# An attention stage's zero fills, input load and group loads, moved between engines and blocks

**Profiler page.** The page is one execution under the profiler, slowest core; times in us unless marked ns, Lnnn a source line. Parts: engine busy times, 40 slices in busy tenths (PEclk is TensorE's granted clock), DMA queues, the critical chain, the costliest instruction groups (busy, mean ns, idle before and its releaser), DMA issues. The chain is left out here.

```text
span 1687.8 us, 26397 instructions
## 1 busy us (share of the span) xinstructions
PE 1514.8 (90%) x8338; PEld 1206.9 (72%) x8338; DVE 1360.0 (81%) x2220; ACT 982.4 (58%) x1690; POOL 522.8 (31%) x485
## 2 busy tenths in 40 slices
PE   4289999977799786999999999999999999787997
PEld 3145556546688554888888888888888888665886
DVE  6287777636798835999999999999999999766886
ACT  2045555554355344777777777777777777443553
POOL 4402211122354432233332233332233330013543
PEclk9599999997999987999999999999999999888999
DMA  3600100000344364343223343223343223003374
GB/s 108 183 1 22 36 20 20 1 20 11 61 88 89 79 238 106 76 88 83 54 50 86 76 87 80 56 51 79 83 87 77 56 54 75 20 10 70 78 84 60
DMA packets 81001, 113.82 MB, mean 67 GB/s; under 512 B 6834, under 2 KB 59058, under 8 KB 80819
## 3 DMA queue, kind: packets, MB, share of 16 engines
q1 hardware_dynamic: 80082, 109.98, 29.1%
q10 hardware_dynamic: 864, 3.15, 0.6%
HBM read 46.86 MB, written 15.86 MB: 37 GB/s over the span
## 5 line engine op out<-in xcount | busy, mean ns | idle before, releaser
L242 ACT ACTIVATE ab_PTh<-PS 128x512 fp32r<-128x512 f32 x512 | 278.7, 596 | 213.5 <-PE PS L196 213.5
L248 DVE TENSOR_TENSOR ab_PTl<-PS,ab_PTh 128x512 fp32r<-128x512 f32 x512 | 329.4, 685 | 30.1 <-ACT ab_PTh L242 19.6
L222 DVE TENSOR_REDUCE ab_nmax<-PS 128x1 f32<-128x1024 f32 x256 | 311.0, 1215 | 30.7 <-PE PS L184 30.7
L228 ACT ACTIVATE ab_probs<-PS,ab_nmax 128x1024 f32<-128x1024 f32 x256 | 286.7, 1120 | 2.6 <-DVE ab_nmax L222 2.6
L196 PE MATMUL PS<-ident,ab_probs 128*128 128x128 f32 x2048 | 266.5, 273 | 0.1
L196 PEld LDWEIGHTS PS<-ident,ab_probs 128*128 128x128 f32 x2048 | 237.6, 141 | 27.9 <-issue 1.1
L182 PE MATMUL PS<-ab_K,ab_QS 128*128 128x512 f32 x512 | 224.0, 438 | 13.3 <-PEq L1130 12.4
L659 DVE TENSOR_REDUCE pa_NMP<-PS 128x4 f32<-128x512 f32 x288 | 176.4, 683 | 64.9 <-PE PS L539 64.2
L184 PE MATMUL PS<-ab_K,ab_QS 128*128 128x512 f32 x512 | 202.3, 395 | 0.0
L213 PE MATMUL PS<-ab_PTl,ab_V 128*128 128x512 f32 x512 | 201.9, 394 | 0.0
L213 PE MATMUL PS<-ab_PTh,ab_V 128*128 128x512 f32 x512 | 200.5, 392 | 0.8 <-ACT ab_OT L258 0.8
(11 more groups left out here) (188 smaller groups left out, 2668.8 us busy)
## 6 DMA issues: line engine op xcount, KB each, us to landing
e_cw<-cw SPq DMA_DIRECT2D x16, 1024.0 KB, 16.2
ab_K<-ab_rh SPq DMA_DIRECT2D x64, 256.0 KB, 5.0
ab_K<-ab_T SPq DMA_DIRECT2D x64, 256.0 KB, 5.1
ab_QS<-ab_rh SPq DMA_DIRECT2D x32, 256.0 KB, 3.0
ab_QS<-ab_T SPq DMA_DIRECT2D x32, 256.0 KB, 3.7
ab_VS<-v_b SPq DMA_DIRECT2D x16, 512.0 KB, 4.2
e_raw<-in_f_w SPq DMA_DIRECT2D x20, 384.0 KB, 16.2
v_b<-ab_probs SPq DMA_DIRECT2D x8, 512.0 KB, 2.6
```

What stands on the lines that cost most here:

```text
L222: nc.vector.tensor_reduce(nmax[:, k % 4:k % 4 + 1], src, AX.X, ALU.max, negate=True).then_inc(A.max_ready, 1)
L228: nc.scalar.activation(prob[k % 2][:, 0:w], flat(bank(k))[:, 0:w], ACT.Exp, bias=nmax[:, k % 4:k % 4 + 1], scale=1.0, **kw).then_inc(A.p_r ...
L242: nc.scalar.activation(part(k, PTh, a, b), src(m, a, b), ACT.Copy).then_inc(A.ph_ready, 1)
L248: nc.vector.tensor_tensor(part(k, PTl, a, b), src(m, a, b), part(k, PTh, a, b), ALU.subtract).then_inc(A.pl_ready, 1)
```

**Old kernel.**

| | before |
|---|---|
| median of three runs (lowest to highest) | 1688.87 us (1688.76 to 1691.67) |
| the profiled execution's own time | 1689.69 us |
| its span in the profile | 1687.8 us |
| busy: PE, DVE, ACT, POOL | 1514.8, 1360.0, 982.4, 522.8 us |
| PE busy in 30 to 45 us of the span | 15.0 of 15 us |
| PE busy in 50 to 75 us | 0.0 of 25 us |
| PE busy in 120 to 130 us | 10.0 of 10 us |

**Computes.**

```python
x = x + attn_a(layernorm(x))    # 16 heads of 8, rotary, causal softmax
x = x + ffn(layernorm(x))       # 8 experts, top 2, and 2 shared ones
x = x + attn_b(layernorm(x))    # 16 heads of 64, rotary, no mask
x = x + ffn(layernorm(x))

def attn_a(x):                  # per batch b
    q, k = rope(x @ W_q), rope(x @ W_k);  v = x @ W_v
    scores = where(causal, -inf, q @ k.T / sqrt(128))
    return softmax(scores) @ v @ W_o
```

**Change tried.** X is loaded in four parts inside the layernorm's block instead of in a block of its own, and the identity is made there too. The fills are spread: POOL clears `NM`, `one`, `KZ[0]` and `NMP`, DVE the three `QB` and `KZ[1]` ahead of its statistics, ACT `KZ[2]` ahead of its square root, half of `Va` behind it and the other half at the start of the next block. The rows of ones go out in the layernorm's block. In the rotary block SP stores batch 0 and loads group 0 only; the stores of batch 1 (before on ACT's queue) and the loads of groups 1 and 2 are issued by SP at the start of the attention's block. The low and high tiles of q and k now lie where `PT` comes to lie, so ACT keeps its wait for the stores, and DVE loses it. Weights and tables have a semaphore each.

```diff
--- before.py
+++ after.py
@@ -63,7 +63,7 @@
         self.wait()
 
 
-def layernorm_transposed(nc, tag, X, xh, xl, ident, PS, meanwhile=None, nrm=None):
+def layernorm_transposed(nc, tag, X, xh, xl, ident, PS, meanwhile=None, nrm=None, ahead=None):
 
 
 
@@ -79,6 +79,7 @@
         block = c.enter_context(nc.Block())
         if meanwhile:
             meanwhile(block)
+        ahead = ahead or {}
 
         def low(dve, g):
             dve.wait_ge(hi_ready, g + 1)
@@ -89,7 +90,11 @@
             ch = Chain(dve, dve_done)
             dif, mean, var, root, half, rstd, t = (st[:, i, :] for i in range(7))
             tt, ts = nc.vector.tensor_tensor, nc.vector.tensor_scalar
+            if "vector" in ahead:
+                ahead["vector"](dve)
             for a in range(NT):
+                if "arrived" in ahead:
+                    ahead["arrived"](dve, a)
                 ch.step(nc.vector.bn_stats(bn[:, a, :], X[:, a, :]))
             ch.wait()
             me, ve, mo, vo = (bn[:, :, i] for i in (1, 2, 4, 5))
@@ -118,14 +123,20 @@
 
         @block.scalar
         def _(act):
+            if "scalar" in ahead:
+                ahead["scalar"](act)
             act.wait_ge(var_ready, 1)
             nc.scalar.activation(st[:, 3, :], st[:, 2, :], ACT.Sqrt).then_inc(root_ready, 1)
+            if "scalar_then" in ahead:
+                ahead["scalar_then"](act)
             for g in range(4):
                 act.wait_ge(tr_ready, g + 1)
                 nc.scalar.activation(xh[:, g * C:(g + 1) * C], PS[:, g, :], ACT.Copy).then_inc(hi_ready, 1)
 
         @block.tensor
         def _(pe):
+            if "tensor" in ahead:
+                ahead["tensor"](pe)
             for g in range(4):
                 for a in range(4):
                     pe.wait_ge(norm_ready, 4 * g + a + 1)
@@ -314,8 +325,10 @@
         Wo = sb("Wo", [P, P], f32)
         mask = sb("mask", [P, P], f32)
         mask4 = sb("mask4", [P, 2, C], f32r)
-        wide_ld, wo_ld, one_ld, split, v_ready, filled = (
-            sem(n) for n in ("wide_ld", "wo_ld", "one_ld", "split", "v_ready", "filled"))
+        w_ld, tab_ld, wo_ld, one_ld, split, v_ready, filled, dve_filled, act_filled, qk_done = (
+            sem(n) for n in ("w_ld", "tab_ld", "wo_ld", "one_ld", "split", "v_ready", "filled", "dve_filled",
+                             "act_filled", "qk_done"))
+        x_ld = [sem(f"x_ld{g}") for g in range(4)]
         qk_st = [sem(f"qk_st{b}") for b in range(B)]
         kq_ld = [sem(f"kq_ld{i}") for i in range(3)]
 
@@ -330,6 +343,9 @@
         with ExitStack() as c:
             sb = lambda n, s, t: c.enter_context(nc.sbuf_tensor(f"pa_{n}", s, t))
             sem = lambda n: c.enter_context(nc.semaphore(f"pa_{n}"))
+            qkh = sb("qkh", [P, 2, N], f32r)
+            qkl = sb("qkl", [P, 2, N], f32r)
+            one = sb("one", [P, S], f32r)
             W = sb("W", [P, 5, P], f32)
             Wh = sb("Wh", [P, 5, P], f32r)
             Wl = sb("Wl", [P, 5, P], f32r)
@@ -338,36 +354,72 @@
             def prepare(block):
                 @block.sync
                 def _(sp):
-                    sp.dma_start(W[:, :, :], d["a_w"].rearrange("k e f -> e k f")).then_inc(wide_ld, 16)
-                    sp.dma_start(tab[:, :, :], d["a_tab"].rearrange("k f s -> f k s")).then_inc(wide_ld, 16)
+                    x_dram = d["x"].rearrange("b (t p) e -> p (b t) e", p=P)
+                    for g in range(4):
+                        sp.dma_start(X[:, 4 * g:4 * g + 4, :], x_dram[:, 4 * g:4 * g + 4, :]).then_inc(x_ld[g], 16)
+                    sp.dma_start(W[:, :, :], d["a_w"].rearrange("k e f -> e k f")).then_inc(w_ld, 16)
+                    sp.dma_start(tab[:, :, :], d["a_tab"].rearrange("k f s -> f k s")).then_inc(tab_ld, 16)
                     sp.dma_start(Wo[:, :], d["a_wo"]).then_inc(wo_ld, 16)
+                    sp.wait_ge(filled, 5)
+                    sp.wait_ge(dve_filled, 4)
+                    sp.wait_ge(act_filled, HG)
+                    for G in range(3):
+                        for i in range(HG):
+                            r = slice(GR * i + MR, GR * i + MR + 1)
+                            sp.dma_start(words(KZ[G][r, i, :]), words(one[r, :])).then_inc(one_ld, 16)
 
                 @block.gpsimd
                 def _(pool):
+                    nc.gpsimd.memset(ident[:, :], 0.0).then_inc(filled, 1)
+                    pool.wait_ge(filled, 1)
+                    nc.gpsimd.affine_select(out=ident[:, :], in_=ident[:, :], compare_op=ALU.not_equal, fill=1.0,
+                                            base=0, pattern=[[-1, P]], channel_multiplier=1).then_inc(filled, 1)
+                    nc.gpsimd.memset(NM[:, :, :], 0.0).then_inc(filled, 1)
+                    nc.gpsimd.memset(one[:, :].bitcast(f32), 1.0).then_inc(filled, 1)
+                    nc.gpsimd.memset(KZ[0][:, :, :].bitcast(f32), 0.0).then_inc(filled, 1)
+                    for i in range(2):
+                        nc.gpsimd.memset(NMP[i][:, :, :, :], BIG).then_inc(filled, 1)
                     nc.gpsimd.memset(mask[:, :], 0.0).then_inc(filled, 1)
-                    pool.wait_ge(filled, 1)
+                    pool.wait_ge(filled, 8)
                     nc.gpsimd.affine_select(out=mask[:, :], in_=mask[:, :], compare_op=ALU.is_ge, fill=MASKED,
                                             base=0, pattern=[[-1, P]], channel_multiplier=1).then_inc(filled, 1)
-                    nc.gpsimd.memset(Va[:, :, :, :], 0.0).then_inc(filled, 1)
-                    pool.wait_ge(wide_ld, 32)
+                    pool.wait_ge(w_ld, 16)
                     nc.gpsimd.tensor_copy(Wh[:, :, :], W[:, :, :]).then_inc(split, 1)
                     pool.wait_ge(split, 1)
                     nc.gpsimd.tensor_tensor(Wl[:, :, :], W[:, :, :], Wh[:, :, :], ALU.subtract).then_inc(split, 1)
-                    pool.wait_ge(filled, 3)
-                    nc.gpsimd.memset(Va[:, :, :, DA:DA + 1], 1.0).then_inc(filled, 1)
                     nc.gpsimd.tensor_copy(mask4[:, 1, 0:P], ident[:, :]).then_inc(filled, 1)
+                    pool.wait_ge(filled, 9)
                     nc.gpsimd.tensor_copy(mask4[:, 0, :].rearrange("p (a q) -> p a q", q=P),
                                           mask[:, :].unsqueeze(1).broadcast_to([P, 4, P])).then_inc(filled, 1)
 
-            layernorm_transposed(nc, "ln1", X, xh, xl, ident, PS, prepare)
-
-            one = sb("one", [P, S], f32r)
-            qkh = sb("qkh", [P, 2, N], f32r)
-            qkl = sb("qkl", [P, 2, N], f32r)
+            def clear_queries(dve):
+                for i in range(3):
+                    nc.vector.memset(QB[i][:, :].bitcast(f32), 0.0).then_inc(dve_filled, 1)
+                nc.vector.memset(KZ[1][:, :, :].bitcast(f32), 0.0).then_inc(dve_filled, 1)
+
+            def arrived(dve, a):
+                if a % 4 == 0:
+                    dve.wait_ge(x_ld[a // 4], 16)
+
+            zero = flat(NM[:, :, :])
+
+            def clear_keys(act):
+                act.wait_ge(filled, 3)
+                for i in range(HG):
+                    nc.scalar.activation(KZ[2][:, i, :], zero, ACT.Copy).then_inc(act_filled, 1)
+
+            def clear_values(act, first):
+                for u in range(first, first + U // 2, 4):
+                    nc.scalar.activation(Va[:, u:u + 4, :, :].rearrange("p u t r -> p (u t r)"), zero,
+                                         ACT.Copy).then_inc(act_filled, 1)
+
+            layernorm_transposed(nc, "ln1", X, xh, xl, ident, PS, prepare, None, {
+                "vector": clear_queries, "arrived": arrived, "scalar": clear_keys,
+                "scalar_then": lambda act: clear_values(act, 0), "tensor": lambda pe: pe.wait_ge(filled, 2)})
+
             T = [(sb(f"Tc{i}", [P, C], f32)[:, :], sb(f"Ts{i}", [P, C], f32)[:, :]) for i in range(3)]
             rot = [sb(f"rot{i}", [P, C], f32)[:, :] for i in range(3)]
-            mm, v_mm, mid, rot_ready, qk_hi, qk_done = (
-                sem(n) for n in ("mm", "v_mm", "mid", "rot_ready", "qk_hi", "qk_done"))
+            mm, v_mm, mid, rot_ready, qk_hi = (sem(n) for n in ("mm", "v_mm", "mid", "rot_ready", "qk_hi"))
             block = c.enter_context(nc.Block())
 
             rounds = [(b, w, t) for b in range(B) for w in range(2) for t in range(2)]
@@ -384,14 +436,9 @@
                 for w in range(2):
                     sp.wait_ge(qk_done, 2 * (w + 1))
                     store(sp, 0, w)
-                sp.wait_ge(filled, 16)
-                for G in range(3):
-                    for i in range(HG):
-                        r = slice(GR * i + MR, GR * i + MR + 1)
-                        sp.dma_start(words(KZ[G][r, i, :]), words(one[r, :])).then_inc(one_ld, 16)
                 sp.wait_ge(qk_st[0], 96)
-                for G in range(3):
-                    load_group(sp, G)
+                sp.wait_ge(one_ld, 192)
+                load_group(sp, 0)
 
             @block.tensor
             def _(pe):
```

(49 more changed lines are left out.)

**Predicted.** The prediction took SP's queue ahead of the attention's block as the bound: 24.4 us there plus 1.5 us in the layernorm make 26 us, from 1688.9 to 1663 us, between 1655 and 1671.

**Effect.** Run time went down by 1.7%.

The changed kernel takes 1660.30 us (median of 4 runs, 1660.00 to 1661.51) against 1688.92 us for the kernel before in the same session: 28.6 us less, a ratio of 0.9833 (95% interval 0.9817 to 0.9849). The forecast was 1663 us.

A forecast was written before the change was run, and what follows sets the result against it.

The forecast's parts named there:

- What bounds: Before the first score matmul: PE stands idle for 33.0 us, until 79.39 us, waiting for SP's queue.
- The sum of the queue: Ahead of the attention's block: group 0 loadable from 49.3 us, 3.2 us issues, 2.5 us landing: 55 us, 24.4 us sooner.
- the layernorm's 1.5 us "on balance": In the layernorm: some 3 us back from a small DVE operation, against DVE's own fills; 1.5 us gained.
- DVE's fills: In the layernorm: DVE first fills 7168 elements per partition, about 6 us, mostly covered by X's transfer.
- Carried to the end: From the attention's block on: it should carry all of the 24.4 us to the end.
- The other side: In the attention's block: batch 1 stores and 16 loads take 35 us, all given back, 1690 us; slower 0.02.

**Why the prediction was right, and one term too small.**

The main cause of the 28.6 us is the order of SP's queue ahead of the attention's block. Before, from batch 0's last store to the first score matmul SP waited for POOL's fills, issued twelve rows of ones and then 24 loads beside batch 1's stores: 36.1 us. After the change it waits for the stores to land and issues eight loads: 12.2 us. Of the 27.7 us by which that matmul moved, these 23.9 are the bulk; the layernorm and the rotary block gave 3.7. Putting both parts of the queue back, with X's load and Va's fill left as changed, brought the kernel from 1660.3 to 1680.6 us.

- **What bounds.** The prediction read PE's 33.0 us of idle time, ended by the opening of the block, as a wait for SP's queue. That held: the idle time is 9.5 us now, and every run moved the first score matmul as its queue moved. There was a second chain under it: POOL's fills also stood ahead of the last four rotary rounds, and DVE's last rotary operation ended at 61.3 us before and at 47.1 after the change. Now it ends only 1.3 us ahead of SP's last issue (48.4 us), so a still shorter queue would soon wait for the rounds.
- **The sum of the queue.** The prediction had 6.0 us for the stores' landing, 3.2 for eight issues and 2.5 for the last landing; measured were 5.6, 3.2 and 3.3. It expected 24.4 us, the trace has 23.9. Within it, putting POOL's fills and the rows of ones back costs 11.2 us, the rows alone 5.7. Putting groups 1 and 2 and batch 1's stores back ahead of the block costs 13.1, of which 4.5 are the loads themselves and 8.6 the stores beside them: an issue on SP took 0.36 us alone and up to 1.8 us then. In the prediction the 24 loads of before are one stretch of 16.3 us; the runs split it. The Trainium skill, "DMA: Bandwidth & Descriptors", section "Issuing engines are not separate DMA queues", says that transfers started from different engines run on the same 16 DMA engines; these issue times agree.
- **The step that failed: the layernorm's 1.5 us "on balance".** It was made of 3 us back from the one small operation that POOL's long zero fill held up, less half of that for DVE's own fills. The first rotary matmul came 4.0 us sooner. The stretch from DVE's first statistic to its first normalised tile shrank from 10.9 to 5.7 us: 3.5 us by that operation (3.65 us, now 0.17), and 1.7 us by two more (0.67 and 1.39 us, now 0.17 each) which the prediction put at nothing. Against it the statistics began 0.7 us later, and 0.4 us were lost behind that tile. The two had been slow beside POOL's split of the weights, as the timeline of the kernel before shows:

```profile
16.08 0.72 POOL L353 CAST pa_Wh<-pa_W 128x640 fp32r<-128x640 f32 x1 [0.98 <-DMA pa_tab<-in_a_tab]
16.16 0.67 DVE L109 TENSOR_TENSOR ln_st<-ln_st 128x16 f32<-128x16 f32 x1
...
16.88 1.54 POOL L355 TENSOR_TENSOR pa_Wl<-pa_W,pa_Wh 128x640 fp32r<-128x640 f32 x1
17.07 1.39 DVE L111 TENSOR_TENSOR ln_st<-ln_st 128x16 f32<-128x16 f32 x1
```

The fill had ended at 15.09 us; what released the split at 16.08 was the load of the tables, which shared a semaphore with the weights. After the change, with a semaphore for each, the split runs from 8.04 to 10.38 us beside the statistics, which keep their length (3.12 us, before 3.19). With the fill put back on POOL alone the first rotary matmul went from 22.76 to 25.92 us, 3.2 of the 4.0 us; the kernel took 1662.7 us (1659.9 to 1665.4), which by itself is not clear of 1660.3. The other 0.8 us, between X's load in parts, the block that is gone and the separate semaphores, no run takes apart. Which operations suffer depends on what POOL runs: beside the fill DVE's tensor_tensor operations kept 0.17 to 0.19 us and its first tensor_scalar stood until the fill ended, while beside the split tensor_tensor ones grew too. The Trainium skill, "Advanced Engine Details and Errata", section "VectorE Performance Modes", says that DVE's second port is shared with GpSimd, so that two-port operations and GpSimd's block each other; the tensor_scalar operation that lasted until POOL's fill ended, 3.65 us before and 2.63 us with the fill put back, agrees.

- **DVE's fills.** About 6 us mostly hidden behind X, said the prediction. They ran from 1.11 to 8.44 us, 7.3 us with their gaps, and the statistics began 0.7 us later than before. With the fills of QB, KZ and NMP back on POOL between the rounds, the last part of X was there at 7.25 us and the statistics ended 3.4 us sooner (8.12 instead of 11.48); but then three small operations ran beside POOL's work on the weights and masks (0.71, 1.48 and 0.59 us), and the first rotary matmul came only 1.1 us sooner.
- **Carried to the end.** It was, with 0.9 us more: from the first score matmul to the first exponential it took 13.4 us before and 12.5 after. The rows point to TensorE's clock. PE had been idle in both, for 33.0 and 9.5 us, and starts at the lower level (1.2 GHz, granted 0.50 and 0.55 in the first window), but after the change the higher level (2.4 GHz) comes in the second window and stays, while before it was lost again in the third, behind a window in which PE was busy for 2.59 of 4 us. The windows of 4 us from about the first score matmul (busy time of PE, its weight loads, DVE, ACT and POOL; then the granted clock, the DMA share and GB/s) show it, of the kernel before and then of the changed one:

```profile
79.00:83.00 4.00, 3.62 (x9) 2.49 (x9) 2.23 (x4) 0.00 (x0) 0.00 (x0) 0.50 0.76 166
83.00:87.00 4.00, 2.59 (x7) 1.08 (x6) 4.00 (x7) 0.00 (x0) 0.00 (x0) 0.90 0.06 14
87.00:91.00 4.00, 3.50 (x11) 2.57 (x12) 2.53 (x6) 0.00 (x0) 0.00 (x0) 0.57 0.00 0
```

```profile
51.30:55.30 4.00, 3.58 (x9) 2.49 (x9) 2.19 (x4) 0.00 (x0) 0.00 (x0) 0.55 0.97 353
55.30:59.30 4.00, 2.45 (x6) 0.88 (x6) 4.00 (x7) 0.00 (x0) 0.00 (x0) 1.00 1.00 357
59.30:63.30 4.00, 3.29 (x13) 2.02 (x14) 3.15 (x7) 0.42 (x1) 0.00 (x0) 1.00 0.75 193
```

This 0.9 us is not shown to follow from the change, and may be luck. With Va's fill alone put back on POOL, so with the changed queue and 9.6 us of idle time ahead of the first score matmul, the higher level was lost too (granted 0.50, 0.75 and 0.68 in the three windows from 53.77 us), and the same stretch took 13.5 us. With the rows of ones alone put behind the stores it was kept (0.50, 0.99 and 1.00 from 55.87 us), and the stretch took 12.5 us.

- **The other side.** It was feared that batch 1's stores and 16 loads, issued behind the opening, would hold back the exponentials and group 1. In the changed kernel they take SP from 48.90 to 64.61 us, and in the waits after the first score matmul no engine is released by a transfer: the first exponential waits for PE. The margin is small: the last of those stores, issued at 54.37 us, took 6.2 us to land, and ACT goes on at 62.88. With the 16 loads put back ahead of those stores, the first exponential did wait for the stores, until 68.05 us.

By terms, the forecast of 26 us was 2.2 us short at the layernorm and the rotary block (3.7 against 1.5), 0.5 us over at the queue (23.9 against 24.4), and had nothing for the 0.9 us of the clock. Why the clock falls back in some of these kernels and not in others, when PE was no busier in the second window where it stays (2.45 us, against 2.59 before), is open; no run was made for it.

**What to carry to other kernels.**

When all engines sit idle at the opening of a stage, read the DMA queue's own rows in the timeline: a queue that works in order adds up every wait and every issue ahead of the one transfer that the stage needs first. Issue that one first and leave the rest to the other side of the opening, and keep bulk stores from running beside it, since an issue of 0.36 us took up to 2.5 us here beside them. Constant fills belong where their engine is idle and no neighbour suffers; a fill on POOL that looks free can hold up small operations on DVE (0.17 us became 3.65 here).

**What the runs showed of the hardware.**

- An issue of a 96 KB load took SP mostly 0.36 us in a quiet stretch (0.41 from one to the next). With 512 KB stores under way from ACT, it took up to 1.8 us in the kernel with groups 1 and 2 and those stores put back, and up to 2.5 us in the one with the fills put back as well. An issue of a row of ones (4 KB) took 0.59 us, as well beside the 2 MB load of the tables in the layernorm's block; right behind the last store two of them took 1.65 and 1.20 us.
- POOL's fill of 128x8192 held DVE's operation with one tile as its source (a tensor_scalar on 128x16, 2.63 and 3.65 us instead of 0.17) until it ended; operations with two tiles as sources, issued during the same fill, took 0.17 to 0.19 us. Beside POOL's split of the weights, a cast and a subtraction that read tiles, some of the operations with two sources were slow too (0.58 to 1.48 us).
- POOL's fill was not slowed by DVE's: 128x4096 took 3.51 us on POOL, partly beside DVE's own fills, and 3.52 us in the kernel before, with no fill on DVE. DVE took 3.47 us for as much, partly beside POOL's fill; no run has it without.
